# Cross-attention and a mixture of experts on eight cores: gates by fours, silu on ScalarE, weighing on VectorE, loads in pieces, new order

## The chip, the cores and the metric

One Trainium2 chip, all eight of its cores, each with eight of the 64 batches. A core has TensorE (PE in the profile, its weight loads PEld), VectorE (DVE), ScalarE (ACT), GpSimd (POOL) and SyncE (SP), which only issues transfers here. The metric is the device time in microseconds of the slowest core, as the median of several executions.

## The reference

Per batch there are 128 tokens of width 128 and 77 context rows:

```python
x = x + xattn(layernorm(x), ctx)       # 16 heads of 8: softmax(q k^T / sqrt 8) v, then w_out; all with biases
x = x + ffn(layernorm(x))
# ffn, per token:
g = sigmoid(xf @ gate_w.T)             # 16 experts, the 4 largest are kept
combine = top4(g) / sum(top4(g))       # the other 12 are 0
h = silu(xf @ e_win) * (xf @ e_vin) * combine     # 16 experts x 64
routed = h @ e_wout
shared = silu(xf @ ws_in) * (xf @ vs_in) @ ws_out # 128 wide
return shared + routed
```

All tensors are float32.

## The kernel before

Everything of a core stays in SBUF; each engine works through a list of steps written out by hand (`PE_ORDER`, `ACT_ORDER`, `DVE_ORDER`, `POOL_ORDER`), `name:n` being step `name` for batch, quarter or piece n. An engine takes its steps strictly in the order of its list, and semaphores tie the lists together. A step moved in a list moves every wait behind it.

**Attention, batch n (0 to 7).** `stats1`, `mean1` (VectorE), `scale1` (GpSimd: two small instructions for 1/sqrt) and `norm1` (VectorE, L606) make the normalised x. `turn` (TensorE, L769, L770) turns x and the 78 context rows (77 and a filler) into PSUM, `turned` copies them out (ScalarE, L460, L461), `project` makes Q and K (L777, L778). `high` (ScalarE, L473) and `low_qk` (VectorE, L614) add the biases and split each into a rounded float32r part and a rest, since three fast matmuls of parts stand for one float32 product. SyncE's `spread` then issues six transfers inside SBUF (L367 for K into `kp`, L371 for Q into `qa`), three of each, that stack high and low parts on partitions. `keys` (GpSimd, for batch 0 VectorE, L342) multiplies K with a head mask. `score:4n` to `4n+3` (TensorE, L803, L804) make the scores of four quarters, `part_max` (VectorE, L623) their maxima, `turn_max` and `maxima` bring these into `qa` as extra rows, `shifted` (L825) makes the scores once more with the maximum taken off, `expo` (ScalarE, L506) the exponentials. `project_v`, `values` and `tail_values` make V; `attend` (L844), `heads_out`, `turn_heads`, `one_over`, `normalise`, `turn_normal`, `heads_turned`, `project_out`, `residual1` give x2.

**Gates, per batch.** `stats2`, `mean2`, `scale2`, `norm2` (VectorE, L666), `turn_ffn`, `ffn_in` (ScalarE: a copy and a rounded copy), `ffn_in_low` (GpSimd), `gate` (TensorE), `gate_exp` (ScalarE), then nine small VectorE instructions in seven steps, `gate_den` (L674) to `gate_comb`, `turn_comb` (L883), `comb_turned` and `comb_low`: `combT` holds the gate weights, high and low.

**FFN, 18 pieces.** Four batches are a group of 512 columns; a group has nine pieces of 128 hidden rows (q = 0 and 9 are the shared expert, the others two experts each). `hidden:q` is six matmuls of 512 columns (L907 to L909, twice), `tanh:q` (ScalarE, L538), `gated:q` and `times_value:q` (VectorE, L713, L721: (tanh + 1) * h, then half of that times v). `weights:q` (TensorE, L926) spreads the gate weights over the hidden rows. For q = 1 to 8 `spread_weight` copies them out of PSUM (ScalarE, L545) and `weigh` multiplies on GpSimd (L439); from 10 on `weigh` is VectorE's (L727) and reads PSUM. `round_hidden` (ScalarE, L552) and `low` (GpSimd, L444, or VectorE for q in 0, 3, 6, 17, L732) split the product, `down:q` (L942 to L944) adds it up in `acc_ps`. `group_sum`, `turn_sum`, `residual2` finish a group, and SyncE stores it.

**Weights and loads.** SyncE issues x 0, ctx 0, x 1 to 7, ctx 1 to 7, out_w, win, vin (each of the two 576 KB), then the spreads; wout goes behind spread 0, pick behind spread 1. ScalarE issues qkv and ident. VectorE splits win, vin and wout (`split_weights`). `warm` steps are matmuls of zeros whose result nobody reads (L757, two matmul records each); 19 stand ahead of score:0 and 10 between score:0 and score:31.

Of the kernel before, what the change touches and what calls it, by code (L numbers as in the profile page):

```python
# [77 lines left out]
warm:0 warm:0 warm:0 turn:0 warm:0 project:0 warm:0 output_bias:0 warm:0 project_v:0 warm:0 warm:0 turn:1 project:1  # L78
warm:0 warm:0 warm:0 warm:0 warm:0 warm:0 warm:0 warm:0 project_v:1 warm:0 warm:0 warm:0 score:0 warm:0 turn:2
score:1 score:2 project:2 score:3 warm:0 warm:0 warm:0 project_v:2 warm:0 turn_max:0 score:4 warm:0 score:5 warm:0  # L80
shifted:0 score:6 turn:3 shifted:1 score:7 shifted:2 project:3 warm:0 warm:0 attend:0 score:8 turn_max:1 project_v:3
score:9 turn_heads:0 shifted:3 shifted:4 score:10 turn:4 score:11 shifted:5 turn_normal:0 warm:0 project:4
project_out:0 attend:1 project_v:4 score:12 turn_max:2 score:13 turn_heads:1 turn:5 score:14 shifted:6 project:5
score:15 turn_normal:1 shifted:7 shifted:8 turn_ffn:0 project_out:1 project_v:5 gate:0 turn_max:3 attend:2 shifted:9
score:16 turn:6 shifted:10 turn_heads:2 score:17 shifted:11 turn_comb:0 score:18 project:6 score:19 turn_ffn:1
turn_normal:2 attend:3 project_v:6 score:20 project_out:2 turn_heads:3 turn:7 score:21 score:22 gate:1 turn_max:4
project:7 score:23 shifted:12 shifted:13 turn_normal:3 shifted:14 project_out:3 project_v:7 turn_max:5 score:24
# [938 lines left out]
```

## Time and profile before

| | |
|---|---|
| median of 3 runs | 145.73 us (145.71 to 147.7) |
| profiled execution | 146.67 us |
| its span on the slowest core (core 4) | 144.6 us |
| spans of the eight cores | 136.1 to 144.6 us |
| mean granted TensorE clock of the cores | 0.871 to 0.954 |
| busy: PE, DVE, ACT, POOL | 115.8, 104.5, 71.2, 72.8 us |

The span runs from the first to the last instruction of a core; the execution's time is 2.07 us more. Busy time is the sum of an engine's instructions where they overlap counted once. The granted clock is a share of full speed: at 0.5 TensorE runs at 1.2 GHz, at 1 at 2.4 GHz.

### The profile page before, as it was taken

The numbers are of one execution on the slowest core, as the hardware profiler recorded it, in microseconds if no ns is written. First come the engines' busy times: TensorE is split into PE (matmuls) and PEld (weight loads), VectorE is DVE, ScalarE is ACT, GpSimd is POOL, SyncE is SP. The second block draws the span as 40 slices with busy tenths as digits, with TensorE's granted clock in tenths as the row PEclk, the third lists the DMA queues.
The fourth block names the chain that finished last, engine by engine and source line by source line (L and its number), as shares of the span: only waits on it lengthen the run. The fifth ranks groups of instructions, "written<-read, shape, count | busy, mean of one in ns | idle before, by whom it ended". The sixth has DMA issues, their size and how long they took to land. (4 is left out here: it accounts for less than half of the span.)

```text
span 144.6 us, 2526 instructions; the slowest of 8 cores (136.1 to 144.6 us)
## 1 busy us (share of the span) xinstructions
PE 115.8 (80%) x806; PEld 94.8 (66%) x806; DVE 104.5 (72%) x280; ACT 71.2 (49%) x200; POOL 72.8 (50%) x97
## 2 busy tenths in 40 slices
PE   4433899499889859979579998797798949999980
PEld 3323799489778648869459877564576726878850
DVE  3206657995598896597855669679989999979821
ACT  3110213166768944598336367485676625364330
POOL 7306996247363770266412201269496993734820
PEclk9999999955999985699776589999999999999999
DMA  4882266030202210202000000000000000002002
GB/s 125 208 245 111 64 167 187 25 84 2 72 18 57 70 54 5 69 18 69 23 2 0 0 0 7 0 0 0 0 0 5 2 0 0 0 0 73 0 0 73
DMA packets 10646, 6.63 MB, mean 46 GB/s; under 512 B 4042, under 2 KB 10170, under 8 KB 10634
## 3 DMA queue, kind: packets, MB, share of 16 engines
q1 hardware_dynamic: 10346, 6.14, 15.2%
q10 hardware_dynamic: 288, 0.35, 0.8%
q8 instruction: 6, 0.10, 0.3%
q14 instruction: 6, 0.05, 0.1%
HBM read 3.43 MB, written 0.52 MB: 27 GB/s over the span
## 5 line engine op out<-in xcount | busy, mean ns | idle before, releaser
L342 POOL TENSOR_TENSOR kz<-kp,ident_s 100x1024 fp32r<-100x1024 f32 (+1 forms) x14 | 19.2, 1392 | 16.6 <-DMA kp<-qk_part 16.5
L444 POOL TENSOR_TENSOR hid_lo<-hid,hid_hi 128x512 fp32r<-128x512 f32 x14 | 18.4, 1318 | 8.7 <-ACT hid_hi L552 8.6
L757 PE MATMUL acc_ps<-mx 128*128 128x128 f32 x58 | 14.1, 393 | 1.9 <-POOL mx L392 1.9
L757 PEld LDWEIGHTS acc_ps<-mx 128*128 128x128 f32 x58 | 12.1, 293 | 1.9 <-POOL mx L392 1.9
L552 ACT CAST hid_hi<-hid 128x512 fp32r<-128x512 f32 x18 | 10.9, 619 | 4.0 <-DVE hid L727 3.9
L431 POOL TENSOR_SCALAR ve<-mv 128x1 f32<-128x1 f32 x8 | 1.8, 225 | 20.8 <-DVE mv L662 20.8
L623 DVE TENSOR_REDUCE mx<-score_ps 128x4 f32<-128x312 f32 x20 | 9.4, 472 | 3.8 <-PE score_ps L804 3.8
L439 POOL TENSOR_TENSOR hid<-hid,weight 128x512 f32<-128x512 f32 x8 | 10.3, 1291 | 3.4 <-DVE hid L721 3.3
L844 PE MATMUL back<-pT,vz 128*32 128x128 f32 x256 | 11.9, 345 | 0.0
L825 PE MATMUL exp_ps<-qa,kz 100*128 100x128 f32 (+1 forms) x60 | 9.6, 289 | 1.4 <-ACT qa L495 1.2
L506 ACT ACTIVATE pT<-exp_ps 128x512 f32<-128x512 f32 (+1 forms) x15 | 9.0, 597 | 3.1 <-PE exp_ps L825 2.8
L803 PE MATMUL score_ps<-kz,qa 96*128 96x256 f32 x20 | 8.1, 407 | 2.6 <-DVE mx L623 1.6
L844 PEld LDWEIGHTS back<-pT,vz 128*32 128x32 f32 x256 | 8.8, 139 | 1.6 <-issue 0.8
L825 PEld LDWEIGHTS exp_ps<-qa,kz 100*128 100x128 f32 (+1 forms) x60 | 7.9, 194 | 2.4 <-ACT qa L495 1.6
L538 ACT ACTIVATE th<-hin_ps 128x512 f32<-128x512 f32 x11 | 6.6, 600 | 5.7 <-PE hin_ps L909 5.6
L487 ACT COPY vz<-front 64x64 f32<-64x64 f32 x16 | 3.3, 208 | 10.9 <-PE front L786 10.7
L495 ACT CAST qa<-hin_ps 4x128 fp32r<-4x128 f32 x24 | 6.1, 256 | 3.4 <-PE hin_ps L812 3.0
L666 DVE TENSOR_SCALAR xln<-x,mv,rs 128x128 f32<-128x128 f32 x8 | 6.9, 862 | 1.1 <-POOL rs L433 1.0
L721 DVE SCALAR_TENSOR_TENSOR hid<-ga,vin_ps 128x512 f32<-128x512 f32 x11 | 7.5, 682 | 0.2
L713 DVE SCALAR_TENSOR_TENSOR ga<-th,hin_ps 128x512 f32<-128x512 f32 x11 | 7.5, 680 | 0.0
L515 ACT COPY o_s<-back 128x256 f32<-128x256 f32 x8 | 3.0, 373 | 8.8 <-PE back L844 8.7
L942 PE MATMUL acc_ps<-hid_hi,wout_hi 128*128 128x512 f32 x18 | 7.2, 400 | 0.0
(161 smaller groups left out, 355.1 us busy)
## 6 DMA issues: line engine op xcount, KB each, us to landing
...
kp<-qk_part SPq DMA_DIRECT2D x24, 39.0 KB, 2.0
win_f<-in_win SPq DMA_DIRECT2D x1, 576.0 KB, 10.6
vin_f<-in_vin SPq DMA_DIRECT2D x1, 576.0 KB, 9.6
wout_f<-in_wout SPq DMA_DIRECT2D x1, 576.0 KB, 4.8
...
```

The lines of the kernel that those rows point to most:

```text
L342: last = eng.tensor_tensor(kz[:, n % 4, :, c0:c0 + QUART * w].rearrange("p u (l k) -> p u l k", l=QUART), kp[:, n % 2, :, k0:k0 + w].bitca ...
L439: pool.tensor_tensor(hid[:, q % HBUF, :], hid[:, q % HBUF, :], weight[:, w % WBUF, :], ALU.mult).then_inc(pool_hid_ok, 1)
L444: pool.tensor_tensor(hid_lo[:, s, :], hid[:, s, :], hid_hi[:, s, :].bitcast(F32), ALU.subtract).then_inc(pool_lo_ok, 1)
L506: act.activation(pT[rows, n % 2, 4 * c:4 * c + 4, :], exp_bank(n, c)[rows, :].rearrange("p (t q) -> p t q", t=4), ACT.Exp, scale=SCALE).th ...
L552: nc.scalar.copy(hid_hi[:, s, :], hid[:, s, :]).then_inc(hid_hi_ok, 1)
L623: dve.tensor_reduce(mx[:, n, u, 0:QUART], score_bank(n, u)[:, 0:KW].rearrange("p (l k) -> p l k", l=QUART), AX.X, ALU.max).then_inc(mx_par ...
L713: dve.scalar_tensor_tensor(out=ga[:, s, :], in0=th[:, s, :], scalar=1.0, in1=hin_bank(q)[:, :], op0=ALU.add, op1=ALU.mult).then_inc(ga_ok, 1)
L721: dve.scalar_tensor_tensor(out=hid[:, q % HBUF, :], in0=ga[:, q % 2, :], scalar=0.5, in1=vin_bank(q)[:, :], op0=ALU.mult, op1=ALU.mult).th ...
L757: pe.matmul(acc_ps[:, 0:WARM], mx[:, NB - 1, :, :].rearrange("p u c -> p (u c)"), mx[:, NB - WARM // TOK:, :, :].rearrange("p n u c -> p ( ...
L803: pe.matmul(by_head[:, :, 0:MAIN], qa[0:PARTS, s, u, :], kz[0:PARTS, s, u, 0:KM], start=True, stop=True)
L825: last = pe.matmul(exp_bank(n, c)[0:w, 128 * t:128 * t + 128], kz[:, s, u, c0:c0 + w], qa[:, s, u, :], start=True, stop=True)
L844: last = pe.matmul(pv_ps[VC * g:VC * g + VC, TOK * half:TOK * half + TOK], vz[:, s4, PAIRS * tail + t, :], pT[:, s, 8 + t // 2 if tail els ...
```

## The change

- **Gates by fours.** `gate`, `gate_exp`, `gate_den` to `gate_comb`, `turn_comb`, `comb_turned`, `comb_low`, `ffn_in` and `ffn_in_low` run once for each group of four batches, in place of once per batch. The raw gates, their exponentials, the denominators and the kept values lie in PSUM (`small_ps`). The largest-value searches stay one per batch.
- **Silu.** Pieces 0 to 3 keep tanh and `gated`. From piece 4 on ScalarE's Silu writes `ga` itself, `gated` goes, and `times_value` is a plain product. `ga` has three buffers in place of two.
- **Weighing.** All 16 `weigh` steps are VectorE's and read PSUM; `spread_weight` and the buffer `weight` go. Of the `low` steps only that of piece 17 stays on VectorE.
- **Loads.** x and ctx come as batches 0, 1, 2 to 3, 4 to 7. ScalarE issues ident, qkv, out_w at the start, and win, vin, wout, pick in `load_w:0` to `3`, each behind a wait for the landing of a Q spread (batches 0 to 3).
- **Context.** The host lays ctx out in 128 rows: the 13 tail rows four times, 12 rows of zeros, the 64 main rows. `turned` is then one copy; K is projected from columns 39 to 127 (89 wide), so `kp` rows have 89 elements.
- **K of batch 0 first.** `first_turn_k`, `first_turned_k`, `first_project_k`, `first_high_k`, `first_low_k` make K of batch 0 without x. `spread` becomes `spread_k` and `spread_q`.
- **Rounding of the weights** (`split_high`) goes from VectorE to ScalarE; the rests (`split_low`) stay. `scale1` runs for batches 0, 1, 2 to 3 and 4 to 7 at once. `norm1` and `norm2` stay where they are.
- **New lists.** All four orders are rewritten. There are 33 `warm` steps ahead of score:0 and 23 between score:0 and score:31; `hidden:0` stands behind score:31 instead of ahead of it.

```diff
-LENT, LENT_F = 6, 6
+LENT = 6
-WARM = 128
-HBUF, WBUF = 6, 2
+HBUF = 6
-DVE_LOW = (0, 3, 6, 17)
-DVE_WEIGH = (10, 11, 12, 13, 14, 15, 16, 17)
+RS1 = ((0, 1), (1, 2), (2, 4), (4, 8))
+LOADS = ((0, 1), (1, 2), (2, 4), (4, 8))
+TANH = 4
+GBUF = 3
+DVE_LOW = (17,)
...
+hidden:10 turn_comb:1 hidden:11 hidden:12 weights:10 weights:11 down:5 down:6 hidden:13 hidden:14 weights:12
...
+first_turned_k:0 first_high_k:0 turned:0 high:0 values:0 turned:1 high:1 load_w:0 values:1 turned:2 high:2 maxima:0
+values:2 expo:0 expo:1 turned:3 expo:2 load_w:1 high:3 split_high:0 heads_out:0 values:3 load_w:2 turned:4 maxima:1
...
+preset:0 stats1:0 mean1:0 norm1:0 stats1:1 first_low_k:0 mean1:1 bias_rows:0 stats1:2 mean1:2 stats1:3 mean1:3
+norm1:1 low_qk:0 stats1:4 norm1:2 tail_values:0 mean1:4 norm1:3 stats1:5 mean1:5 stats1:6 mean1:6 keys:0 low_qk:1
...
+        def small_ps(g, c):
+            return group_bank(g)[:, GROUP * EXPERTS * c:GROUP * EXPERTS * c + GROUP * EXPERTS].rearrange("p (b e) -> p b e", b=GROUP)
...
+            act.dma_start(ident_s[:, :], ident_d).then_inc(ident_in, 16)
             act.dma_start(qkv_s[:, :], qkv_d).then_inc(qkv_in, 16)
-            act.dma_start(ident_s[:, :], ident_d).then_inc(ident_in, 16)
+            act.dma_start(out_w_s[:, :], out_w_d).then_inc(o_in, 16)
+
+            def load_w(i):
+                dst, src, done = ((win_f[:, :], win_d, win_in), (vin_f[:, :], vin_d, vin_in), (wout_f[:, :], wout_d, wout_in),
+                                  (pick_f, pick_d, pick_in))[i]
+                act.wait_ge(q_in[i % 2], 48 * (i // 2 + 1))
+                act.dma_start(dst, src).then_inc(done, 16)
...
+            def silu(q):
+                if q == TANH:
+                    act.wait_ge(ga_ok, TANH)
+                act.wait_ge(hin_mm, q + 1)
+                if q >= GBUF:
+                    act.wait_ge(hv_ok, q - GBUF + 1)
+                act.activation(ga[:, q % GBUF, :], hin_bank(q)[:, :], ACT.Silu).then_inc(ga_ok, 1)
...
+            def gate_den(g):
...
+                dve.tensor_scalar(small_ps(g, 2), small_ps(g, 1), 1.0, None, ALU.add).then_inc(gden_ok, 1)
...
+                if q < TANH:
+                    dve.scalar_tensor_tensor(out=hid[:, q % HBUF, :], in0=ga[:, q % GBUF, :], scalar=0.5, in1=vin_bank(q)[:, :],
+                                             op0=ALU.mult, op1=ALU.mult).then_inc(hv_ok, 1)
+                else:
+                    dve.tensor_tensor(hid[:, q % HBUF, :], ga[:, q % GBUF, :], vin_bank(q)[:, :], ALU.mult).then_inc(hv_ok, 1)
...
+            def first_project_k(n):
+                pe.wait_ge(first_turned, 1)
+                pe.wait_ge(qkv_in, 16)
+                pe.matmul(first_ps[:, CTX:CTX + KX], wk_s, xcT[:, 0, K_AT:CTX], start=True, stop=True).then_inc(first_mm, 1)
```

## Rows read from the trace of the kernel before

**Rows 1.** Windows of core 4: us, then busy us of each engine, PEclk, DMA, GB/s.
```profile
0.00:22.75 22.75, 13.36 (x57) 12.02 (x57) 9.44 (x36) 4.17 (x13) 12.76 (x32) 1.00 0.56 158
22.75:82.07 59.32, 50.03 (x466) 43.68 (x466) 44.90 (x134) 35.12 (x114) 28.02 (x36) 0.82 0.15 41
82.07:118.78 36.71, 30.58 (x194) 22.57 (x192) 31.83 (x81) 21.98 (x55) 21.23 (x22) 0.97 0.00 1
118.78:142.00 23.22, 21.81 (x94) 16.53 (x94) 18.36 (x29) 9.99 (x18) 10.81 (x9) 1.00 0.04 11
142.00:144.60 2.60, 0.00 (x0) 0.00 (x0) 0.00 (x0) 0.00 (x0) 0.00 (x0) 1.00 0.34 101
```
**Rows 2.** Timeline of PE: start us, us, instruction, idle before and its releaser.
```profile
17.68 3.70 PE L757 MATMUL acc_ps<-mx 128*128 128x128 f32 x16
...
22.75 0.36 PE L803 MATMUL score_ps<-kz,qa 96*128 96x256 f32 x1
...
54.09 0.44 PE L883 MATMUL acc_ps<-ident_s,comb 128*80 128x128 f32 x1 [1.71 <-DVE comb L701]
```
**Rows 3.** Timeline of DVE.
```profile
10.98 0.49 DVE L598 BATCH_NORM_STATS2 st<-x_s 128x6 f32<-128x128 f32 x2 [5.34 <-DMA x_s<-in_x]
...
13.48 0.54 DVE L614 SCALAR_TENSOR_TENSOR qk_part<-front,qkv_s,qk_part 128x78 fp32r<-128x78 f32 x2
...
19.11 1.49 DVE L342 TENSOR_TENSOR kz<-kp,ident_s 100x1024 fp32r<-100x1024 f32 x2
...
51.03 2.00 DVE L666 TENSOR_SCALAR xln<-x,mv,rs 128x128 f32<-128x128 f32 x1
...
71.48 0.17 DVE L674 TENSOR_SCALAR gden<-gexp 128x16 f32<-128x16 f32 x1
```
**Rows 4.** Timeline of ACT, batch 0.
```profile
8.01 0.59 ACT L473 ACTIVATE qk_part<-front,qkv_s 128x78 fp32r<-128x78 f32 x2 [1.23 <-PE front L778]
```
**Rows 5.** Timeline of SP: issues of transfers.
```profile
3.70 2.42 SPq L374 DMA_DIRECT2D win_f<-in_win  x1
...
14.04 1.97 SPq L367 DMA_DIRECT2D kp<-qk_part  x3
```
**Rows 6.** DMA issues: KB each, median us from issue to landing.
```profile
kp<-qk_part SPq DMA_DIRECT2D x24, 39.0 KB, 2.0
win_f<-in_win SPq DMA_DIRECT2D x1, 576.0 KB, 10.6
```
**Rows 7.** The chain that ended last: start us, us, what.
```profile
126.36 0.23 PE hin_ps L907
...
139.70 0.25 PE acc_ps L944
...
141.30 0.69 DVE win_f L737
```
**Rows 8.** Groups of instructions by line: busy us, mean ns, idle before.
```profile
L439 POOL TENSOR_TENSOR hid<-hid,weight 128x512 f32<-128x512 f32 x8 | 10.3, 1291 | 3.4 <-DVE hid L721 3.3 <-ACT weight L545 0.2
...
L713 DVE SCALAR_TENSOR_TENSOR ga<-th,hin_ps 128x512 f32<-128x512 f32 x11 | 7.5, 680 | 0.0
L666 DVE TENSOR_SCALAR xln<-x,mv,rs 128x128 f32<-128x128 f32 x8 | 6.9, 862 | 1.1 <-POOL rs L433 1.0
...
L732 DVE TENSOR_TENSOR hid_lo<-hid,hid_hi 128x512 fp32r<-128x512 f32 x4 | 5.0, 1250 | 1.1 <-ACT hid_hi L552 1.1
L674 DVE TENSOR_SCALAR gden<-gexp 128x16 f32<-128x16 f32 x8 | 4.9, 614 | 0.7 <-ACT gexp L528 0.5
...
L545 ACT COPY weight<-comb_ps 128x512 f32<-128x512 f32 x6 | 3.5, 589 | 3.5 <-PE comb_ps L926 2.9 <-POOL hid L439 0.6
...
L460 ACT ACT_TABLE_LOAD x1 | 1.3, 1283 | 1.7 <-PEq L1016 1.7
...
L511 ACT CAST pick<-th 80x1024 fp32r<-80x1024 f32 x1 | 1.0, 1037 | 0.0
```
**Rows 9.** Timeline of POOL.
```profile
51.05 2.42 POOL L342 TENSOR_TENSOR kz<-kp,ident_s 100x1024 fp32r<-100x1024 f32 x2
```

More of the change, by code:

```diff
@@ L43 @@
 KW = KM + KT
-QK = TOK + KEYS
+CTX = 128
+PAD = MAIN - KT
+KX = MAIN + PAD + TAIL
+K_AT = KT - TAIL
+QK = TOK + KX
 PARTS = 3 * QD
@@ L77 @@
 PE_ORDER = """
[L78 to L87, printed above, removed]
@@ L93 @@
[L93 to L97 removed]
+warm:0 warm:0 warm:0 warm:0 warm:0 warm:0 warm:0 warm:0 warm:0 warm:0 warm:0 warm:0 first_turn_k:0 warm:0 warm:0
@@ new lines @@
+shifted:14 turn_ffn:1 turn_ffn:2 project_v:7 turn_normal:3 attend:4 project_out:3 score:24 warm:3 turn_max:5
+turn_heads:4 score:25 warm:3 warm:3 score:26 shifted:15 shifted:16 score:27 turn_normal:4 shifted:17 turn_max:6
+warm:3 attend:5 turn_ffn:3 project_out:4 score:28 shifted:18 turn_heads:5 score:29 gate:0 turn_normal:5 score:30
+shifted:19 project_out:5 score:31 hidden:0 turn_max:7 shifted:20 hidden:1 shifted:21 attend:6 shifted:22 hidden:2
+turn_heads:6 shifted:23 turn_comb:0 hidden:3 turn_normal:6 attend:7 project_out:6 weights:1 down:0 turn_heads:7
@@ new lines @@
+heads_turned:5 gate_exp:0 expo:19 tanh:0 maxima:7 expo:20 tanh:1 round_hidden:0 expo:21 heads_out:6 expo:22 tanh:2
+expo:23 comb_turned:0 tanh:3 heads_turned:6 heads_out:7 round_hidden:1 silu:4 heads_turned:7 round_hidden:2 silu:5
+silu:6 round_hidden:3 ffn_in:1 silu:7 round_hidden:4 round_hidden:5 gate_exp:1 round_hidden:6 silu:8 round_hidden:7
+round_hidden:8 silu:9 silu:10 round_hidden:9 comb_turned:1 silu:11 silu:12 round_hidden:10 silu:13 round_hidden:11
+silu:14 round_hidden:12 group_sum:8 round_hidden:13 silu:15 round_hidden:14 silu:16 silu:17 round_hidden:15
@@ L149 @@
+low:2 scale2:7 low:3 ffn_in_low:1 low:4 low:5 low:6 low:7 low:8 low:9 low:10 low:11 low:12 low:13 low:14 low:15
+low:16
 """
@@ L315, in in_half @@
         def in_half(sems, n):
-            return sems[min(n, 1)]
+            return sems[next(j for j, (a, b) in enumerate(LOADS) if a <= n < b)]
         def group_of(tile, g):
@@ L327, in build @@
         POOL_LOW = [q for q in range(PIECES) if q not in DVE_LOW]
-        POOL_WEIGH = [q for q in range(PIECES) if q not in DVE_WEIGH and routed(q) is not None]
         def wait_weighed(eng, q):
@@ L557, in group_sum @@
                 nc.scalar.copy(acc_s[:, g % 2, :], acc_ps[:, :]).then_inc(acc_ok, 1)
-            run(ACT_ORDER, (round_pick, turned, high, values, maxima, expo, heads_out, heads_turned, ffn_in, gate_exp, comb_turned,
-                            tanh, spread_weight, round_hidden, group_sum))
+            run(ACT_ORDER, (first_turned_k, first_high_k, load_w, round_pick, split_high, turned, high, values, maxima, expo, heads_out, heads_turned,
+                            ffn_in, gate_exp, comb_turned, tanh, silu, round_hidden, group_sum))
         @block.vector
@@ L952, in turn_sum @@
                 last.then_inc(acc_turn_mm, 1)
-            run(PE_ORDER, (warm, output_bias, turn, project, project_v, score, turn_max, shifted, attend, turn_heads, turn_normal, project_out,
+            run(PE_ORDER, (warm, output_bias, first_turn_k, first_project_k, turn, project, project_v, score, turn_max, shifted, attend, turn_heads, turn_normal, project_out,
                            turn_ffn, gate, turn_comb, hidden, weights, down, turn_sum))
```

425 lines of the change are left out of this document (203 added, 222 removed).

## The prediction

> **What bounds the kernel now.** I read the windows first, cut where the work changes: up to the first score matmul (22.75 us), from there to the last one (82.07), from there to the start of TensorE's last dense run (118.78), to the last product (142.0), and the store (2.6) [rows 1, 2]. They show three limits. Stage A (0 to 22.75) is bound by arrivals: TensorE is busy 13.4 us, mostly with warming matmuls, and VectorE sits 5.34 us until the bulk of x has landed at 10.98 [rows 1, 3]. The first low parts of batch 0 start at 13.48 although ScalarE's half was done at 8.60: in VectorE's order they stand behind statistics of batches 1 to 3 and a copy that needs the output weights [rows 3, 4]. Its K rows are then taken up at 19.11, 5.1 us after the first of their issues at 14.04, since 1.15 MB of FFN weights went out ahead of them on that queue; the median of such an issue is 2.0 us [rows 3, 5, 6]. Stage B (59.3 us, eight batches of attention) has TensorE busy 50.0 us at a mean granted clock of 0.82: 9.3 us idle, and 9.0 of the 50.0 lost to the half clock (1.2 GHz) [rows 1]. Stage C (82.07 to 142.0, 59.9 us) is bound by VectorE in its first 36.7 us (busy 31.8, 87%; TensorE idle 6.1) and by TensorE after that: the chain of work that ended last is one matmul behind another every 0.23 us, then copy, turn and add, 2.05 us from 139.95 [rows 1, 7].
>
> **The first batch.** K no longer waits for the normalised x; ident is issued ahead of qkv, x and ctx come in four growing pieces, and the large weights leave SP's queue. K of batch 0 needs only ctx 0, ident and qkv; where both halves were ready at 8.60, I put its low part alone at 6.5. Three issues of 0.66 us [rows 5] end at 8.4; at 2.0 us to land it is there at 10.4, at 5.1 us (512 KB of x and ctx stand ahead on SP) at 13.5. Q's low part still stands behind statistics of batches 2 and 3 and the bias row: x 2 to 3 is SP's fifth load, about 1.0 MB have to move by then, at the 158 GB/s of stage A [rows 1] 6.3 us, so 7 to 8.3; its issues end at 10.3 and it lands at 12.3 to 15. `keys:0` takes 1.5 us on VectorE [rows 3]. First score at 13.3 (12 to 17): **A loses 9.5 us** (5.8 to 10.7).
>
> **Attention.** The gate chains of single batches go. Eight denominators cost 4.9 us at 614 ns for 16 elements, where the same instruction took 0.17 us at other times [rows 3, 8]: it waits for GpSimd. They are now made over four batches at once in PSUM, as are the kept values. The rounding of the three weight matrices goes to ScalarE, where the cast of 80x1024 took 1.04 us [rows 8], so 1.2 us each for 1152; ScalarE is busy 35 of 59 us in B and hides it, unless it stands still: `load_w` holds its whole queue until a Q spread has landed, with `values:1`, and later `turned` and `maxima`, behind it, and project_v, the tails and the maxima of VectorE wait for those; 0 to 2 us each, once or twice on the path.
> The bill is TensorE's. Its work at full clock is 50.0 x 0.82 = 41.0 us; `hidden:0` moves past the last score (1.4), six or seven small gate steps go (1.2), ctx is turned and projected with 128 and 89 columns in place of 78 (+0.8): 39.2. 23 warm steps stand here where 10 stood, two matmuls of 0.23 each [rows 2]: +6.1. If they lie in idle time alone and no clock is lost, the idle time stays at 9.3 and B is 48.5; if they all add, 54.6; with half of the clock loss back too, 59.1. What made the idle time is partly left: the layer-norm product `norm2:1` took 2.00 us on VectorE from 51.03, while GpSimd multiplied key rows from 51.05, and behind product and gate chain TensorE waited 1.71 us; the clock was down after that [rows 2, 3, 9]. The chain is gone, the product is not. I take 52.8, nearer to the lower end, as the warm steps stand where a wait stood (15 of the 23 before score:10): **B loses 6.5 us** (0.2 to 10.8).
> By the Trainium skill (SBUF — State Buffer, Who interferes with whom) a VectorE product in its two-port mode and a GpSimd instruction shut each other out for a whole instruction, and whichever started first holds the port pair. 
>
> **FFN.** On VectorE `gated` goes for 14 of 18 pieces (0.68 us each), eight weighings of that size come, three `low` go (1.25 each), and gate chains of five batches (about 14 us here) become two of some 2.7: 9.5 - 5.4 + 3.75 + 8.6 = 16 us less of 50 [rows 8]. It is no longer the bound. GpSimd loses eight weighings (1.29) and gains three `low` of the same size. ScalarE loses eight copies of weights (0.59) and exchanges tanh for silu at the same width [rows 8]. New is the table: tanh:3, silu:4, `gate_exp:1`, silu:8 change function three times, where the trace has one table load of 1.28 us in all [rows 8]. With silu in a table of its own that is 3.8 us (0 if it isn't) on an engine that is busy 32 of 60 us, but each holds up silu and so the next free hidden bank: I leave 1.5 us of it on the path.
> The skill (ScalarE: Activation LUTs, What ACT_TABLE_LOAD costs) adds a drain and gives 2.66 us for each change of set, 8 us for three; by that figure the stage would be up to 4 us longer. The one load of this trace stands at the start, so no row shows a drain.
> TensorE's work: 108 hidden, 54 down and 16 weight-spreading matmuls of 512 columns at 0.233 us = 41.5; attention left over about 6; turns and gates 2.5; tail 2.05: 52. In the trace of before that was 50.6 (without `hidden:0`) of 59.9, so 9.3 us were stalls and clock. VectorE's part mostly goes; the one gate chain of the second four and the table loads take its place: `turn_comb:1` stands in TensorE's order behind three `weights`, hidden 8 to 10 and downs 2 to 4, 7.0 us of cover after `gate:1`, against a table load (1.3), the exp (0.2), the gate chain (2.7) and two products between (1.2), 5.4 in all. I take 57.7 (54 to 61): **C loses 2.2 us**.
>
> **Sum.** 9.5 + 6.5 + 2.2 = 18.2. The profiled execution was 146.67 (span 144.6 and 2.07 around it), 0.94 above the median of 145.73: it becomes 128.5, the median 127.5. Within 2% (2.9 us) a change of this kernel couldn't be told from none.
>
> **Rivals.**
> 1. The early start is given back. The spreads of batches 1 to 3 now run beside win, vin and wout one after another (576 KB each, up to 10.6 us to land [rows 6]); at 5.1 instead of 2.0 us for K of batches 1 and 2, less what waits anyway, some 5 us return: 132.5. For it: the 5.1 us of stage A. Against: one load at a time, on another queue. 0.17.
> 2. The gates by fours aren't covered, or products and GpSimd hold each other up in stage C as well (`low`, with both operands in SBUF, averaged 1.25 us on VectorE there, the products from PSUM 0.68 [rows 8]): `turn_comb:0` or `turn_comb:1` waits, 3 to 5 us in all: 131.5. Against: the cover counted above. 0.13.
> 3. TensorE stays dense: B 48.5, C 55: 120.5. For it: VectorE needs only some 77 of 126 us. Against: spread and key rows (3.9 + 2.4 us) [rows 5, 6, 9] are no shorter. 0.11.
> 4. Slower. Silu shares no table with cast and copy. Then from piece 4 on each silu and each `round_hidden` changes tables: 28 loads x 1.28 = 36 us more on ScalarE in a stage of 57.7 where it is busy about 32. It becomes the bound, 68 us in C and more as the banks empty behind it: +22, 150. It decides from about 20 loads (26 us) on. Against: exp, identity, copy and cast run mixed here with one load [rows 8]. The skill (same page, Table sets: the hidden batching unit) has the cheap functions, copy and identity among them, in every set; as far as exp and tanh go, the trace agrees. 0.03.
> 5. The change doesn't do what it says for the time: the first score comes early, but later key rows and clock hold B and C longer by as much: within 2%. 0.03.
>
> **How the numbers follow.** 0.53 for the forecast of 127.5, the rest as given. The range 120 to 136 takes in rivals 1 to 3 and the upper bounds of A and B singly. Faster by over 2%: 0.94; within: 0.03; slower: 0.03.
>
> **What will show it.** First score near 13.3; mean granted clock of B above 0.9; last score near 66; VectorE busy below 85 us; 57 to 58 us from last score to last product; four table loads. I would be wrong if the first score stood beyond 17, if half of B ran at the half clock, if TensorE waited for silu after each piece, or if `turn_comb:1` waited for the gates.

## The result and the profile after

| | before | after |
|---|---|---|
| median of four executions | 146.03 us (145.71 to 147.7) | 127.39 us (127.21 to 132.47) |
| profiled execution, its span | 146.67, 144.6 us | 127.21, 125.1 us |
| spans of the eight cores | 136.1 to 144.6 | 121.7 to 125.1 |
| granted clock of the cores | 0.871 to 0.954 | 0.953 to 0.972 |
| busy PE, DVE, ACT, POOL | 115.8, 104.5, 71.2, 72.8 | 112.1, 77.1, 70.4, 61.4 |

The ratio of after to before is 0.8679, with a 95% interval of 0.8539 to 0.8818: faster. The forecast was 127.5. Where a ratio is missing below, too few executions were undisturbed for one; medians and ranges are over all executions of a kernel.

The windows of after (core 2: window, its length, busy us of PE, PEld, DVE, ACT, POOL, then the granted clock, DMA share, GB/s), cut at the first and the last score, at the turn of the second gate products (`turn_comb:1`), at the last product; they answer to [rows 1]:

```profile
0.00:15.01 15.01, 12.75 (x82) 12.11 (x82) 7.57 (x28) 3.89 (x10) 6.82 (x18) 1.00 0.51 124
15.01:64.85 49.84, 45.98 (x481) 40.37 (x480) 31.17 (x94) 34.04 (x99) 29.06 (x35) 0.93 0.35 90
64.85:98.32 33.47, 30.66 (x200) 23.72 (x198) 24.49 (x79) 21.62 (x40) 15.22 (x17) 0.95 0.01 1
98.32:122.48 24.16, 22.75 (x101) 17.63 (x101) 13.86 (x21) 10.89 (x19) 10.34 (x8) 1.00 0.04 12
```

Stage A is 15.0 us (before 22.75), B 49.8 (59.3), C 33.5 + 24.2 = 57.6 (59.9). VectorE's busy time fell from 44.9 to 31.2 us in B and from 50.2 to 38.4 in C.

The 40 slices of the page (3.13 us each) show two places where the clock is lost: slices 11 to 13, behind the two weak ones 9 and 10, and slice 22, with no weak one ahead of it.

```profile
PE   3998999963999999999999999959999699999970
...
PEclk9999999999558999999995999999999999999997
```

Stage A on TensorE's timeline (start us, length us; in brackets the idle time ahead of it and its releaser) answers to [rows 2]:

```profile
1.89 5.49 PE L782 MATMUL acc_ps<-mx 128*128 128x128 f32 x24 [1.89 <-POOL mx L392]
7.17 0.41 PE L797 MATMUL exp_ps<-ident_s,ctx_s 128*128 128x128 f32 x1
...
15.01 0.39 PE L834 MATMUL score_ps<-kz,qa 96*128 96x256 f32 x1
```

Context 0 is turned at 7.17, directly behind the 12 leading warm steps. On VectorE's timeline (against [rows 3]) K's low part follows at 8.93, Q's at 10.66, the multiplied K rows (`keys:0`) at 13.43, with no idle time ahead of them:

```profile
8.93 0.31 DVE L602 SCALAR_TENSOR_TENSOR qk_part<-exp_ps,qkv_s,qk_part 128x86 fp32r<-128x86 f32 x1 [1.49 <-ACT qk_part L465]
...
10.66 0.35 DVE L632 SCALAR_TENSOR_TENSOR qk_part<-front,qkv_s,qk_part 128x128 fp32r<-128x128 f32 x1
...
13.43 1.53 DVE L345 TENSOR_TENSOR kz<-kp,ident_s 100x1024 fp32r<-100x1024 f32 x2
```

The stall of stage B stands at batch 2. Four timelines of the same core: the issues (SP), GpSimd, ScalarE with its queue (ACTq), TensorE.

```profile
20.65 2.56 SPq L371 DMA_DIRECT2D kp<-qk_part  x3
```
```profile
27.89 2.95 POOL L345 TENSOR_TENSOR kz<-kp,ident_s 100x1024 fp32r<-100x1024 f32 x2 [4.10 <-DMA kp<-qk_part]
```
```profile
22.14 0.34 ACTq L456 DMA_DIRECT2D vin_f<-in_vin  x1
...
28.54 0.33 ACTq L456 DMA_DIRECT2D wout_f<-in_wout  x1
28.91 0.37 ACT L470 COPY xcT<-front 128x256 f32<-128x256 f32 x1 [3.00 <-DMA qa<-qk_part]
```
```profile
26.41 0.61 PE L782 MATMUL acc_ps<-mx 128*128 128x128 f32 x4
...
29.34 0.45 PE L808 MATMUL front<-xcT,qkv_s 128*128 128x86 f32 x2 [2.15 <-ACT xcT L470]
30.89 0.39 PE L834 MATMUL score_ps<-kz,qa 96*128 96x256 f32 x1 [0.84 <-POOL kz L345]
```

K rows of batch 2 are taken up 7.2 us after their first issue; vin's 576 KB were issued beside them, at 22.14. ScalarE stood 3.00 us in the wait of `load_w:2` for Q rows, with `turned:4` queued behind it; TensorE idled 2.15 + 0.84 us, and ran at about half clock after that: two warm steps (four matmuls) took 0.61 us at 26.41 and 1.20 us at 31.40. All eight cores of this execution lost clock here, with 0.51 to 0.68 granted from 30 to 40 us.

The second loss stands at the start of stage C. From 66 to 69 us the granted clock is 0.52 on this core; TensorE had been busy 3.91 us of the 4 before 64 and waited nowhere longer than 0.24 us. A matmul of 512 columns took 0.63 us there and 0.40 at 69.15; some 1.4 us go there. What brought it about was not tried.

```profile
66.06 0.63 PE L941 MATMUL hin_ps<-f_lo,win_hi 128*128 128x512 f32 x1
```

ScalarE's timeline in stage C has three table loads (the fourth is at 2.1 us):

```profile
80.42 1.28 ACT L559 ACT_TABLE_LOAD   x1
...
90.34 1.28 ACT L540 ACT_TABLE_LOAD   x1
91.63 0.21 ACT L540 ACTIVATE score_ps<-score_ps 128x64 f32<-128x64 f32 x1
91.75 0.61 ACT L566 CAST hid_hi<-hid 128x512 fp32r<-128x512 f32 x1
92.38 1.28 ACT L559 ACT_TABLE_LOAD   x1
93.67 0.60 ACT L559 ACTIVATE ga<-hin_ps 128x512 f32<-128x512 f32 x1
```

The first stands ahead of `heads_turned:7`, the others lie on the way to `turn_comb:1`; TensorE's waits in C over 0.3 us, apart from 0.7 in the tail, are these two:

```profile
82.52 0.49 PE L898 MATMUL front<-out_w_s,oT_s 128*128 128x128 f32 x2 [1.25 <-ACT oT_s L531]
...
98.32 0.63 PE L915 MATMUL score_ps<-ident_s,comb 128*80 128x128 f32 x4 [1.09 <-DVE comb L721]
```

Groups of instructions by line (xcount, busy us, mean ns, idle), against [rows 8]: `norm2`, itself unchanged, fell from 862 to 339 ns a piece, while GpSimd's one-column `ve` rose from 225 to 489. The denominators of four batches took 0.23 us together (L690, at 91.87), although GpSimd was at work beside them, as its timeline below shows.

```profile
L431 POOL TENSOR_SCALAR ve<-mv 128x1 f32<-128x1 f32 x8 | 3.9, 489 | 15.4 <-DVE mv L680 15.4
L626 DVE TENSOR_SCALAR xln<-x,mv,rs 128x128 f32<-128x128 f32 x8 | 2.6, 339 | 0.9 <-POOL rs L433 0.9
L716 DVE TENSOR_TENSOR score_ps<-gval,grest 128x64 f32<-128x64 f32 x1 | 1.2, 1186 | 0.0
L690 DVE TENSOR_SCALAR score_ps<-score_ps 128x64 f32<-128x64 f32 x1 | 0.2, 233 | 0.7 <-ACT score_ps L540 0.7
```
```profile
90.34 3.79 POOL L438 TENSOR_TENSOR hid_lo<-hid,hid_hi 128x512 fp32r<-128x512 f32 x3
```

### The profile page after: what moved, and what is told of

Read it like the earlier page. It is cut to its first block, busy times and chain, and to the rows that moved or that the text cites. A ratio compares the mean times of both kernels' runs of the same rounds, so it can differ in the third digit from the quotient of the medians.

```text
span 125.1 us, 2509 instructions; the slowest of 8 cores (121.7 to 125.1 us)
## 1 busy us (share of the span) xinstructions
PE 112.1 (90%) x860; PEld 93.8 (75%) x860; DVE 77.1 (62%) x219; ACT 70.4 (56%) x167; POOL 61.4 (49%) x77
## 4 chain that ended last, share of the span: by engine, by line
PE 58%; DVE 12%; ACT 7%; issue 6%; SPq 5%; DMA 5%; POOL 4%; DVEq 0%; POOLq 0%
PE acc_ps L782 7%; PE back L875 5%; DMA kp<-qk_part 5%; PE exp_ps L856 5%; PE comb_ps L856 3%; PE acc_ps L973 3%; SPq L379 2%; PE acc_ps L975 2%; PE acc_ps L974 2%; POOL kz L345 2%; SPq L371 2%; PE score_ps L834 2%; PE hin_ps L940 2%; ACT hid_hi L566 2%; DVE hid L751 2%
## 5 line engine op out<-in xcount | busy, mean ns | idle before, releaser
L438 POOL TENSOR_TENSOR hid_lo<-hid,hid_hi 128x512 fp32r<-128x512 f32 x17 | 21.8, 1290 | 19.5 <-ACT hid_hi L566 19.4
L782 PE MATMUL acc_ps<-mx 128*128 128x128 f32 x102 | 18.0, 328 | 1.9 <-POOL mx L392 1.9
L782 PEld LDWEIGHTS acc_ps<-mx 128*128 128x128 f32 x102 | 16.1, 237 | 2.1 <-POOL mx L392 1.9
L751 DVE TENSOR_TENSOR hid<-hid,comb_ps 128x512 f32<-128x512 f32 x10 | 6.9, 686 | 3.6 <-PE comb_ps L957 3.3
L632 DVE SCALAR_TENSOR_TENSOR qk_part<-front,qkv_s,qk_part 128x128 fp32r<-128x128 f32 (+1 forms) x15 | 4.3, 323 | 4.9 <-ACT qk_part L479 4.9
L974 PE MATMUL acc_ps<-hid_lo,wout_hi 128*128 128x512 f32 x18 | 7.1, 396 | 0.0
L975 PE MATMUL acc_ps<-hid_hi,wout_lo 128*128 128x512 f32 x18 | 7.1, 396 | 0.0
L746 DVE TENSOR_TENSOR hid<-ga,vin_ps 128x512 f32<-128x512 f32 x7 | 4.8, 685 | 3.7 <-ACT ga L559 1.9
L746 DVE TENSOR_TENSOR hid<-ga,back 128x512 f32<-128x512 f32 x7 | 4.8, 685 | 3.5 <-PE acc_ps L975 2.1
L518 ACT ACTIVATE pT<-comb_ps 128x512 f32<-128x512 f32 (+1 forms) x9 | 5.3, 594 | 2.3 <-PE comb_ps L856 2.2
```

What stands on the lines that cost most here:

```text
L438: pool.tensor_tensor(hid_lo[:, s, :], hid[:, s, :], hid_hi[:, s, :].bitcast(F32), ALU.subtract).then_inc(pool_lo_ok, 1)
L518: act.activation(pT[rows, n % 2, 4 * c:4 * c + 4, :], exp_bank(n, c)[rows, :].rearrange("p (t q) -> p t q", t=4), ACT.Exp, scale=SCALE).th ...
L746: dve.tensor_tensor(hid[:, q % HBUF, :], ga[:, q % GBUF, :], vin_bank(q)[:, :], ALU.mult).then_inc(hv_ok, 1)
L782: pe.matmul(acc_ps[:, c:c + TOK], ident if n else zeros, ident if n else zeros, start=True, stop=True)
L974: pe.matmul(acc_ps[:, :], wout_hi[:, w], hid_lo[:, s, :], start=False, stop=False, skip_group_check=True)
L975: pe.matmul(acc_ps[:, :], wout_lo[:, w], hid_hi[:, s, :], start=False, stop=(p == HT - 1), skip_group_check=True).then_inc(wout_mm, 1)
```

## The experiments

Twelve kernels. The names before and after are the two given kernels; of each group the median of before stands beside it. The table sums them up.

| kernel | median (range), us | before in its group | ratio to before |
|---|---|---|---|
| 1 six leading warm steps fewer | 125.87 (125.7 to 126.39) | 145.83 | |
| 2 wout's load later | 127.27 (127.01 to 128.21) | 145.83 | 0.8736 (0.865 to 0.8822) |
| 3 no warm steps in attention | 134.28 (132.04 to 135.57) | 145.83 | |
| 4 before, loads of after | 148.24 (146.65 to 150.23) | 145.83 | 1.0083 (0.9985 to 1.0182) |
| 5 the same, casts on ScalarE | 148.69 (145.63 to 149.47) | 145.1 | |
| 6 1, casts on VectorE | 125.66 (125.51 to 125.74) | 145.1 | |
| 7 1, vin, wout and pick late | 132.82 (131.31 to 133.6) | 145.1 | |
| 8 1, silu from piece 8 on | 126.37 (125.72 to 127.25) | 145.1 | |
| 9 1, no silu | 128.55 (127.87 to 128.91) | 145.59 | 0.8867 (0.8772 to 0.8963) |
| 10 1 and 2, warm steps in the wait | 123.06 (122.78 to 125.62) | 145.59 | 0.8479 (0.84 to 0.8559) |
| 11 before, 13 more warm steps | 139.13 (138.71 to 140.24) | 145.59 | 0.9622 (0.9471 to 0.9774) |
| 12 10, gates batch by batch | 128.31 (126.8 to 130.21) | 145.75 | |

**1. The start.** In `PE_ORDER` of after:
```diff
-warm:0 warm:0 warm:0 warm:0 warm:0 warm:0 warm:0 warm:0 warm:0 warm:0 warm:0 warm:0 first_turn_k:0
+warm:0 warm:0 warm:0 warm:0 warm:0 warm:0 first_turn_k:0
```

> The changed kernel with 6 instead of 12 warm steps ahead of first_turn_k. Theory: ctx 0, ident and qkv have landed by 5.0 us, but TensorE turns ctx only at 7.17, behind 24 warming matmuls; my 6.5 for the low part of K became 8.93 for that. Six fewer free 2.4 us: K's low part at 6.5, first score at 13.6 to 14 instead of 15.0 (Q is next to come last), median 126.2. Rival: the clock isn't up yet with fewer warming matmuls, or the Q spread comes last by itself: first score unchanged at 15, median 127.4.

The first turn of context 0 went from 7.17 to 4.92 (TensorE's timeline), the first score from 15.0 to 13.6, the median down by 1.5 us. The steps stood on the path. K's low part came at 7.53, 1.4 us earlier than in after and not at the 6.5 expected.

```profile
4.92 0.47 PE L800 MATMUL exp_ps<-ident_s,ctx_s 128*128 128x128 f32 x1
```

**2. The load that holds ScalarE's queue.** In `ACT_ORDER` of after:
```diff
-values:3 load_w:2 turned:4 maxima:1 ... expo:5 values:4
+values:3 turned:4 maxima:1 ... expo:5 load_w:2 values:4
```

> The changed kernel with one step of ScalarE's list moved: load_w:2 (the issue of wout, which waits for the landing of batch 2's Q spread) stands behind expo:5 instead of behind values:3. Theory: the wait holds ScalarE for 3.0 us at 25.9, turned:4 comes late for TensorE (2.15 us idle) and the clock is at its half for most of 28 to 38 (0.67), the only such stretch of the first 65 us; without it TensorE keeps its clock. Stage B loses 3 to 4.5 us, median 123.2, mean granted clock up from 0.953 to 0.98. Rival: another wait comes last there (the K spread of batch 2 landed 5.9 us after its last issue, key rows only at 30.8), so the stall stays on TensorE: within 1 us of 127.4, clock as before.

The wait of 2.15 us went, and another took its place: 0.12 us less in all. On core 3 TensorE now stood 2.99 us for the K rows of batch 2, which GpSimd finished at 30.03, with VectorE's `split_low:0` (3.05 us) beside it from 26.56. Two things arrived late there, and taking away one bought nothing: the rival holds.

```profile
30.09 0.58 PE L835 MATMUL score_ps<-kz,qa 96*128 96x256 f32 x1 [2.99 <-POOL kz L346]
```

**3. Warm steps taken out.** The 23 between score:0 and score:31 of after:
```diff
-score:3 warm:0 project:2 turn_max:0 warm:0 warm:0 warm:0 warm:0 warm:0 warm:0
+score:3 project:2 turn_max:0
```

> The changed kernel without the 23 warm steps behind score:0 (the 33 ahead of it stay). Theory: they stand in idle time and keep the clock: without them TensorE idles some 8 us more in stage B, the mean granted clock of B falls from 0.93 to about 0.83 as in the kernel before, and the time rises by 2 to 6 us, 131. Rival: they are work in TensorE's way (46 matmuls at 0.2 us): 2 to 4 us faster, 124.

6.9 us slower by the medians, more than the 2 to 6 expected. The slowest core sets this time: the mean over all cores and executions rose less, from 123.6 to 127.0. Stage B of its slowest core (the columns as above) had less to do, 52.91 x 0.67 = 35.4 us at full clock against 45.98 x 0.93 = 42.8 in after, and was 7.9 us longer: 17.5 us went to the half clock, 3.2 in after. Idle time hardly grew, from 3.9 to 4.8 us, where 8 more were expected. A warm step is worth (42.8 - 35.4) / 23 = 0.32 us.

```profile
14.70:72.40 57.70, 52.91 (x435) 46.77 (x435) 33.48 (x94) 35.24 (x99) 29.66 (x35) 0.67 0.31 78
```

**4. The loads alone.** Before, with x and ctx in four pieces, win, vin, wout and pick behind spreads 0 to 3, and the splits of the weights later in VectorE's order:
```diff
-sp.dma_start(win_f[:, :], win_d); sp.dma_start(vin_f[:, :], vin_d)
 for n in range(NB):
     spread(n)
+    # n 0, 1, 2, 3: win, vin, wout, pick
-low_qk:3 split_weights:4 ... part_max:11 low_qk:4
+split_weights:0 split_weights:1 low_qk:3 ... part_max:11 split_weights:2 split_weights:3 low_qk:4
```

> The kernel before with one part of the change: x and ctx in four pieces (0, 1, 2 to 3, 4 to 7), and win, vin, wout, pick issued by SyncE behind the spreads of batches 0, 1, 2, 3; the weights' splits stand later in VectorE's list (behind part_max:7, 11, 15), round_pick behind values:5. Theory: the first score comes at 15.5 to 17 instead of 22.75 and most of it reaches the end: 6 us less, 140. Rival 1 of the prediction: the loads now run beside the spreads of batches 1 to 3, K lands 3 us later for each, and some 5 us come back: 144.5.

A miss: the first score came at 19.2, 3.5 us earlier, and the time did not fall. Stage B of its slowest core was 6.8 us longer than in before:

```profile
19.20:85.30 66.10, 54.81 (x468) 48.24 (x467) 45.22 (x136) 35.76 (x114) 29.64 (x36) 0.73 0.23 57
```
TensorE waited 6.0 us in three places for the low parts of Q and K, 2.4 in before (waits grouped by line: total us, times, longest). In VectorE's order these stand behind maxima and splits:

```profile
PE front L791 <- DVE qk_part L619: 6.0, 3, 2.6
```
This run also settles a reading of the prediction. Here no large load went out ahead of K of batch 0, and yet VectorE took its rows up 5.1 us after their first issue, as in before: at 15.84, issued from 10.77. It came to them from `low_qk:1` (15.28), which had waited 1.79 us for ScalarE:

```profile
15.84 1.49 DVE L344 TENSOR_TENSOR kz<-kp,ident_s 100x1024 fp32r<-100x1024 f32 x2
```

**5. The same with the casts on ScalarE** (behind `high:3`, `heads_turned:0`, `heads_turned:1`):
```diff
-    dve.tensor_copy(hi[:, :], f[:, :]).then_inc(split_hi, 1)
+    nc.scalar.copy(hi[:, :], f[:, :]).then_inc(split_hi, 1)
```

> Kernel before with the x and ctx loads in four pieces, the large loads behind spreads, the splits behind maxima of batches 1 to 3 (all this alone: 148.2, with the first score 3.5 us earlier and 6.5 us given back in attention, 6.0 us of it TensorE's wait for the low parts of K and Q), and now also the casts of the three weight matrices on ScalarE. Theory 'these waits came from the casts on VectorE': they fall from 6.0 to under 3, and 142 to 144. Rival 'the chains of single gates and the missing warm steps give the start back': 146 to 148.

148.69: no gain. The waits for the low parts were 7.1 us, not under 3: VectorE now stood for the casts (2.52, 1.26 and 1.17 us) with `low_qk` behind them. That points to the place of these steps in VectorE's order and not to the cast as such; no run moved `low_qk` alone.

**6. The casts back on VectorE** in kernel 1, each directly ahead of its `split_low`:
```diff
-high:3 split_high:0 heads_out:0          # ACT_ORDER
+normalise:0 split_high:0 split_low:0     # DVE_ORDER
```

> Kernel after with six leading warm steps fewer, and the casts of the three weight matrices (1.2 us each) back on VectorE, ahead of their low parts. Theory 'the early start pays only because VectorE was relieved in stage B': each cast holds up a low part of Q and K or a maximum, TensorE stalls once or twice more and falls to the half clock: 128 to 131. Rival 'VectorE has room in stage B (busy 63%)': 125.5 to 126.5.

125.66 against 125.87: the rival holds, VectorE had room. This run's cores differ, and show what the stall is worth. The windows from 24 to 40 us, core 0 and then core 7:

```profile
24.00:30.00 6.00, 4.74 (x40) 4.46 (x40) 5.12 (x14) 3.48 (x11) 4.71 (x6) 1.00 0.72 193
30.00:40.00 10.00, 9.71 (x126) 8.26 (x126) 9.65 (x24) 7.39 (x24) 7.47 (x8) 1.00 0.40 98
```
```profile
24.00:30.00 6.00, 2.50 (x17) 2.00 (x16) 5.78 (x10) 2.33 (x9) 4.16 (x3) 0.88 0.77 176
30.00:40.00 10.00, 10.00 (x76) 9.14 (x77) 5.32 (x12) 4.20 (x12) 6.43 (x8) 0.56 0.18 53
```
Core 0 kept the full clock and ended at 117.6, core 7 at 123.7: some 2.2 us of it are idle time in the first window, 4.4 us the clock in the second. As the time is that of the slowest of eight cores, one core that stalls is enough. Idle time alone does not tell which cores lose the clock: core 1 of after idled 1.70 us from 24 to 30 us and fell to 0.66, core 2 of this run idled 1.93 us and kept the full clock.

**7. The large loads later** in kernel 1 (vin behind `expo:5`, wout behind `expo:8`, pick behind `expo:11`, their splits behind those):
```diff
-load_w:1 high:3 split_high:0 heads_out:0 values:3 load_w:2
+... expo:5 load_w:1 ... expo:8 load_w:2 ... expo:11 load_w:3
```

> Kernel after with six leading warm steps fewer; the loads of vin, wout and pick go out three to six exponentials later (behind expo:5, expo:8, expo:11), and their splits move behind heads_out:3 and heads_turned:4, part_max:23 and part_max:29. With six warm steps fewer alone it was 125.87, with one wait of 2.6 us at batch 2 and 9 us of half clock behind it; with only wout's load moved, the wait of TensorE for the K rows of batch 2 took its place (3.0 us). Theory 'the K and Q spreads of batch 2 are slow because vin moves beside them': their landing falls from 5.9 to about 2 to 3 us, the wait near 28 us goes, and with it the half clock: 120 to 121.5. Rival 'the spreads are slow by themselves (six issues one after another on one queue, 192-byte runs)': within 0.8 us of 125.9. Rival 'the stall only moves to batch 4 or 5, where the loads now are': 124 to 126.

The stall of batch 2 went, and the time rose by 7 us, beyond all three ranges. The first theory is right about the spread: with no large load beside it K of batch 2, issued at 18.18, was masked in one run with K of batch 1 from 19.73 on. Now K of batch 4, issued at 27.95 with vin behind it at 29.47, was taken up 8.0 us later, at 35.98. The late K rows moved with the load, as the third expectation has it, to a place with less lead: 2.13 us of wait, half clock, and behind it waits of 0.86, 1.42 and 1.72 us. Why these followed was not taken apart; the splits had moved too. SyncE's issues, GpSimd's and TensorE's timeline:

```profile
18.18 1.98 SPq L376 DMA_DIRECT2D kp<-qk_part  x3
...
27.95 2.90 SPq L376 DMA_DIRECT2D kp<-qk_part  x3
```
```profile
19.73 4.79 POOL L350 TENSOR_TENSOR kz<-kp,ident_s 100x1024 fp32r<-100x1024 f32 x4 [0.47 <-DMA kp<-qk_part]
...
35.98 2.41 POOL L350 TENSOR_TENSOR kz<-kp,ident_s 100x1024 fp32r<-100x1024 f32 x2 [4.38 <-DMA kp<-qk_part]
```
```profile
38.45 0.58 PE L839 MATMUL score_ps<-kz,qa 96*128 96x256 f32 x1 [2.13 <-POOL kz L350]
```

**8. Tanh for pieces 4 to 7** in kernel 1: two table loads and not four.
```diff
-TANH = 4
+TANH = 8      # gated:4 to gated:7 ahead of their times_value
```

> Kernel after with six leading warm steps fewer, and silu of pieces 4 to 7 undone (tanh on ScalarE, the product on VectorE, four of 0.68 us). Table loads fall from 4 to 2. If the table loads lie on the path at some 1.2 us each, as the wait of 1.3 us for heads turned behind the load at 80.4 and the wait of 1.1 us for the gates say: 124.0 to 124.7. If VectorE's added 2.7 us matter more: 126 to 127. If neither matters: 125.9.

126.37, with a fastest of 125.72 against 125.7: no difference that can be told from noise. Stage C is 64.4 to 121.0, 56.6 us, in kernel 1 64.5 to 121.0, 56.5. The wait of 1.2 us for the heads turned is gone. Waits of TensorE for VectorE came in its place: 0.5 us for a weighed product, and 0.6 in place of 0.2 for x2. So the loads and the products that replace them cancel here; the price of a load alone is not shown.

**9. No silu** in kernel 1: tanh and `gated` for all 18 pieces.
```diff
-TANH = 4
+TANH = 18
```

> Kernel after with six leading warm steps fewer and silu undone for all pieces: tanh on ScalarE, 14 more products of 0.68 us on VectorE (9.5 us), three table loads fewer. Theory of the prediction 'VectorE bound the first 37 us of the FFN stage, and silu takes work off it': VectorE is busy some 47 of 57 us there, 1 to 4 us longer: 127 to 130. Rival 'TensorE's work alone sets the stage, VectorE has room': 125 to 126.5.

2.7 us slower: about 3 us of the change are silu's. Stage C is 60.1 us against 56.5, with VectorE busy 47.0 against 38.2. The place is another than in the prediction, which had VectorE as the bound of the first 37 us. Up to `turn_comb:1` this kernel took 32.9 us and kernel 1 32.3; from there to the last turn (`turn_sum:17`) it took 25.7 and kernel 1 22.8. There TensorE waited for VectorE, for 0.52 us at 112.38 among others:

```profile
64.20:124.30 60.10, 54.84 (x299) 40.41 (x298) 47.00 (x112) 28.69 (x56) 25.39 (x24) 0.97 0.02 6
```
```profile
97.06 0.64 PE L921 MATMUL score_ps<-ident_s,comb 128*80 128x128 f32 x4 [0.90 <-DVE comb L727]
...
112.38 0.47 PE L979 MATMUL acc_ps<-hid_hi,wout_hi 128*128 128x512 f32 x1 [0.52 <-DVE win_f L767]
```

**10. Warm steps in the wait.** Kernels 1 and 2 together, and:
```diff
-turn_max:1 project:4 score:8
+turn_max:1 project:4 warm:0 warm:0 warm:0 warm:0 warm:0 warm:0 warm:0 warm:0 score:8
```

> Kernel after with six leading warm steps fewer, the load of wout behind expo:5, and eight more warm steps (0.30 us each at full clock) ahead of score:8, where TensorE waited for the K rows of batch 2. In the runs so far the cores that kept the full clock after 30 us ended at 117.6 to 118.7, those that lost it at 121 to 125. Theory 'what the stall near 27 us costs is mostly the 10 us of half clock behind it, not its own 2 to 3 us': with warm steps in the wait the clock stays up on nearly all cores, the span is 118 to 120 and the time 120 to 122. Rival 'the warm steps add to the work': 126 to 128.

123.06, outside the 120 to 122 expected, with the three fastest at 122.78 to 123.06. It is 2.8 us below kernel 1 and 4.3 below after, the fastest version here. Kernel 2 alone had brought nothing; kernels 1 and 2 together without the eight steps were not run. The clock moved as the theory has it: from 30 to 40 us seven of the eight cores held 1.00 and one fell to 0.83, where all eight of after had fallen. The profiled execution is a longer one (125.06). Its slowest core has the granted clock of B at 1.00 (below), and then a stage C of 59.8 us at 0.96, where kernel 1 had 56.5 at 1.00. What remains is the next wait of the chain, 1.97 us ahead of `turn:5` at 41.0.

```profile
13.30:63.10 49.80, 45.23 (x498) 39.60 (x497) 32.90 (x95) 34.48 (x99) 28.92 (x35) 1.00 0.37 90
```

**11. Warm steps alone.** Before, with 13 more in the first three fifths of its attention:
```diff
-project_v:2 warm:0 turn_max:0 ... shifted:0 ... project_v:3 ... shifted:3 ... project_v:4 ... shifted:6
+warm:0 x3 project_v:2 ... warm:0 x2 shifted:0 ... warm:0 x2 project_v:3 ... x2 shifted:3 ... x3 project_v:4 ... x1 shifted:6
```

> Kernel before with 13 more warm steps in its attention (as many as after has more), at the places of the first three fifths where TensorE waited. Theory 'the warm steps alone made most of the gain in attention, by keeping the clock': its first loss (29 to 36 us, 3.6 us) and part of the second go: 141 to 143. Rival 'only together with the earlier K rows': 144.5 to 146.5; the 13 steps are up to 3.9 us of work if they don't fall into waits, which would make it 148.

6.5 us faster by the medians, more than expected, from matmuls of zeros alone; the ratio gives 5.5 (3.3 to 7.7), and the slowest execution, 140.24, lies 3.9 below the fastest of before in its group, 144.09. Stage B is 55.2 us against 59.3, its clock 0.88 against 0.82: 4.0 us less idle, 3.0 less lost to the half clock, 2.9 more work. The rest is in stages that were not edited: A 1.15 us shorter, C 2.5. The trace shows VectorE 3.0 us less busy in C; why was not tried.

```profile
21.60:76.80 55.20, 49.87 (x494) 43.62 (x493) 41.62 (x134) 34.94 (x114) 27.55 (x36) 0.88 0.16 45
76.80:134.20 57.40, 52.20 (x286) 39.37 (x284) 47.19 (x110) 31.77 (x73) 31.98 (x30) 0.97 0.02 6
```

**12. The gates batch by batch** in kernel 10, in place, in SBUF: 12 more VectorE instructions in each chain (the expectation says 15, which is a miscount).
```diff
-dve.tensor_scalar(small_ps(g, 2), small_ps(g, 1), 1.0, None, ALU.add)
+for n in range(GROUP * g, GROUP * g + GROUP):
+    dve.tensor_scalar(gden[:, n, :], gexp[:, n, :], 1.0, None, ALU.add)   # the same for value, keep, comb, exp
```

> The kernel of the warm steps in the wait (six leading steps fewer, wout's load behind expo:5, eight warm steps ahead of score:8; 123.06), with the gates by fours undone in place: exp, denominator, reciprocal, kept values and products of each batch alone, in SBUF, at the same points of the orders; that is 15 more small instructions in each of the two chains of VectorE and 3 on ScalarE. Theory of the prediction 'one denominator of 16 elements costs 0.17 us alone and 0.6 us beside GpSimd': each chain grows by 15 times 0.17 to 0.25, 2.5 to 4 us, or by 5 to 6 where denominators meet GpSimd; for the second four TensorE already waits 1.1 us for the products with the weights, so this wait grows to 3.5 to 6 us, and the time is 126 to 129. Rival 'the chain has cover left, the gates by fours bring nothing': 122.8 to 124.

5.3 us slower by the medians, 4.0 by the fastest executions (126.8, 122.78). VectorE's timeline and then GpSimd's: the four denominators took 2.24 us beside GpSimd's `low` from 86.29 to 90.08, where the one of four batches had taken 0.23 beside the same step. TensorE's wait for the products rose from 1.1 in kernel 10 to 2.82 us, less than the 3.5 to 6 expected; behind it the clock was 0.89 from 95 to 110 us, which is 1.5 us. Gates by fours and gates in PSUM were undone together, so their shares are not apart.

```profile
88.03 2.24 DVE L699 TENSOR_SCALAR gden<-gexp 128x16 f32<-128x16 f32 x4 [0.91 <-ACT gexp L547]
```
```profile
86.29 3.79 POOL L444 TENSOR_TENSOR hid_lo<-hid,hid_hi 128x512 fp32r<-128x512 f32 x3
```
```profile
96.31 1.08 PE L931 MATMUL score_ps<-ident_s,comb 128*80 128x128 f32 x4 [2.82 <-DVE comb L736]
```

## Why the prediction was right, and where it was not

The sum was 18.2 us, the traces give 19.5; A fell short by 1.8, B went beyond by 3.0. The forecast of 127.5 lies 0.1 from the median, which is luck: the stages missed in opposite directions, and the profiled execution, forecast at 128.5, was 127.21. Of the signs that I had named, the clock of B (0.93), the last score (64.85), VectorE's busy time (77.1), stage C (57.6) and the four table loads came; the first score did at 15.0 and not near 13.3.

**A: 9.5 predicted, 7.7 measured.** The step that failed is the first low part of K "alone at 6.5". I followed K's inputs and not TensorE's own order: 12 warm steps end at 7.38, and the first turn stands behind them. The low part came at 8.93. Kernel 1 shows this term: 1.4 us of first score for six steps.

Behind it stands a misread row. I put the 5.1 us from the issue of K to `keys:0` in before down to the 1.15 MB ahead on the queue. But VectorE did not idle ahead of 19.11. It came from `low_qk:1`, which had waited for ScalarE, and kernel 4 has the same 5.1 us with no large load ahead. Nor was the queue what TensorE waited for: the K rows were multiplied at 20.60, and TensorE was busy without a wait until its first score at 22.75, with matmuls of zeros and `project_v:1`. VectorE's timeline of before, then TensorE's:

```profile
18.55 0.56 DVE L614 SCALAR_TENSOR_TENSOR qk_part<-front,qkv_s,qk_part 128x78 fp32r<-128x78 f32 x2 [1.11 <-ACT qk_part L473]
```
```profile
21.61 1.39 PE L757 MATMUL acc_ps<-mx 128*128 128x128 f32 x6
```

The 7.7 us are then 2.8 for earlier low parts (13.48 to 10.66), 2.9 for the shorter way from there to `keys:0`, which VectorE's new order has ahead of `low_qk:1`, and 2.1 for TensorE, whose first score now follows the K rows within 0.1 us. In after, too, VectorE goes into `keys:0` without a wait; that its start at 13.43 lies inside the 10.4 to 13.5 that I took from two landing times says nothing for them. The upper one also counted 5.1 us from the last issue, where the row has them from the first.

**B: 6.5 predicted, 9.5 measured.** TensorE's work was put at 39.2 + 6.1 = 45.3 us at full clock and is 42.8. The 6.1 were mis-sized: I took 13 steps at two matmuls of 0.23 each, 0.46 us, from a row of stage A; kernel 3 gives 0.32 for one inside attention, 4.2 for 13. The other 0.6 us I can't place. Idle time is 3.9 and the clock loss 3.2, 7.1 together, where 52.8 left 7.5 and before had 18.3. That sum came out, but the causes that I named carry less than I gave them. Moving the casts off VectorE is worth nothing (kernels 5 and 6). The loads alone are worth nothing (4). The warm steps, which I had put down as a bill with a possible benefit, are the largest single part found: 4.1 us of stage B and 6.5 in all when added to before, 6.9 when taken from after. In after K of batch 4 is projected ahead of score:8, in before behind score:11, one batch more of lead; kernels 4 and 5 suggest that the place of `low_qk` matters, but no run changed this lead by itself, so its share stays open.

**C: 2.2 predicted, 2.3 measured.** The total came out, two of its terms did not, and they cancel. TensorE's work at full clock, 30.66 x 0.95 + 22.75 = 51.9 us, was put at 52. But before was put at 50.6, and its windows [rows 1] give 30.58 x 0.97 + 21.81 = 51.5. So the added work was 0.4 us and not 1.4, and stalls and clock fell from 8.4 to 5.7 and not from 9.3. VectorE was relieved of 11.8 us and not of 16. That this relief shortened the first part is not shown: with silu's share of it undone in kernel 9, that part grew by 0.6 us, and the part behind `turn_comb:1`, which I had given to TensorE, by 2.9. What silu relieved, as far as this comparison shows, is the second part. The gates by fours are borne out by kernel 12, together with their place in PSUM. The 1.5 us for the table loads stay open: in kernel 8 two of the three and four products cancel to 0.1 us. The cover of `turn_comb:1`, 7.0 against 5.4, was wrong in sign by a little: it waited 1.09 us, one of the signs that I had named for being wrong. The exponentials were there at 91.84, and the chain on VectorE took 6.4 us from there, where I had 3.9: three products (0.69 each) stood between and not two, and `gate_keep:1` took 1.19 us.

The Trainium skill's rule on gates (SBUF — State Buffer, Who interferes with whom) I had applied by half, saying that the gates in PSUM escape GpSimd. The denominator did (0.23 us inside GpSimd's `low` of 90.34 to 94.13). `gate_keep` did not, 1.19 us from 96.75 with GpSimd's `low` from 96.58: its output is in PSUM, its two inputs in SBUF, and the same section says that two SBUF inputs contend with GpSimd's reads. The trace agrees. The layer-norm products, left at 862 ns in the sum, took 339 with their code unchanged. In before three of the eight ran long beside a GpSimd instruction (2.00, 1.64 and 1.31 us); in after none starts while GpSimd works, and one `ve` of GpSimd that began during a product took 1.43 us.

**The rivals.** 1 came in part: the K spread of batch 2 beside vin is the stall of after (kernel 7 moved it with the load), 3.0 us idle and 2.6 of 3.2 us of clock. Its reason, the 5.1 us of stage A, was the misread row. It did not make 132.5, as TensorE idled only 0.9 us in the rest of B. 2 came at its smallest (1.09 us). 3 is near what single cores with an unbroken clock show: spans of 118.4 and 118.6 in other executions of after, about 120.6 us as a time by my estimate (2.07 us more); the slowest core never was one of them. 4 is excluded: with silu, cast and copy mixed, there are three loads in C, one at each change between tanh or exp and silu, and none at a cast.

**Two numbers to put right.** K is projected over 86 columns, not 89, and the host's layout of ctx has 14 tail rows four times and 8 rows of zeros (the rows' shape 128x86 shows the first). It changes TensorE's work of B by less than 0.1 us.
